# Cross attention by spectra and a mixture of experts on one core: sums of rows folded twice, the router's logits in column groups, the logistic map on ScalarE, and bodies in another order

## The chip, the core and the metric

The kernel runs on one NeuronCore of a Trainium2 chip. The metric is the device time of one execution in microseconds. A core has five engines with a queue of instructions each, and each works its queue in order: TensorE (PE; its weight loads are shown as PEld), VectorE (DVE), ScalarE (ACT), GpSimd (POOL) and SyncE (SP, which here only issues DMAs). They wait for each other through semaphores.

## The reference

```python
xn = layernorm(x)                                   # x: (32, 512, 512)
s = sigmoid(norm(xn, axis=-1))
for _ in range(10):
    s = 3.9 * s * (1 - s)
q = xn * (1 + 0.1 * (s - 0.5)) * (1 + 0.1 * wave)   # wave: by position
Q, K, V = q @ Wq.T + bq, mem @ Wk.T + bk, mem @ Wv.T + bv     # mem = scale * ctx
F = fft over the 512 positions, each times a filter
x1 = x + ifft(hamilton(hamilton(F(Q), F(K)), F(V))).real      # quaternion products
t = layernorm(layernorm(x1)) * gamma + beta         # 16384 tokens
logits = t @ gate.T                                 # 8 experts, softmax, top 1
slot = rank within the expert, at most 1024 kept
out = x1 + layernorm(x1) + weight * (gelu(t @ wi[e]) @ wo[e])
```

## The kernel before

It has two stages. The first works sequence by sequence (32 of them), the second expert by expert.

**First stage.** For a sequence, the 512 rows of the normalised `x` and of the context are folded (rows n and n + 256 added and subtracted), so that the even and the odd frequencies each need a transform over 256 rows. On TensorE `dft` (L404) takes one of eight units of 128 features (four of the context, w = 0, four of q, w = 1): for even and odd, two float32 matmuls of 256 columns each. A float32 matmul stands in the trace as two passes, each with its own weight load. `project` (L420) multiplies the spectra by the weights: k = 0 and 3 are q in float32, the other four are K and V as three float32r products of high and low parts; each k has two halves, s = 0 (real) and s = 1 (imaginary), and fills one of two PSUM pairs. ScalarE copies the real half out (`real_part` L638), and for even frequencies the row of the two real bins (`real_bin` L645). VectorE brings them into a form for quaternion products (`convert` L913, which frees the PSUM pair), multiplies (`products` L943, two operations of 2048 elements a partition; `sums` L963) and forms spectra again (`back_to_parts` L976). The two real bins of a sequence go through DRAM to 16 partitions, are multiplied on GpSimd (`real_bins` L785) and come back. TensorE's `inverse` (L459) goes back to positions, VectorE adds the residual (`add_even` L990, `add_odd` L1010), and the result lies in `rows`.

Then the router: TensorE turns the rows (`turn` L481), ScalarE copies each block of 128 tokens out of PSUM (`token_block` L662), TensorE takes logits with the block as the weight and 8 columns moving (`logits` L494, four a sequence), and VectorE picks the expert (`choose` L1022) and, once TensorE has the ranks (`ranks` L505) and ScalarE the exponentials (`exps` L670), the slot (`place` L1039). GpSimd scatters the rows (`scatter` L821).

Statistics: ScalarE sums rows and squares (`row_sum`, `square_sum`, L569 to L584), for x and, later, for the tokens (`sums_x2`, `squares_x2`). GpSimd makes the rest in small operations of 128 x 4, each waiting for the one before: `mean_of` (L727), `stats1` (L733: variance, norm, sigmoid, the ten steps of the logistic map as three operations each, and the scale and bias of q: 45 steps and the mean), `stats2` (L761, 11 steps for the tokens). `q_of` (L609) on ScalarE applies q's scale; `choose` and `base_of` (L653, which writes x1 + layernorm(x1)) wait for all of `stats2`.

What sets the order is written out by hand: each engine has a `body` (L381 SP, L518 PE, L676 ACT, L846 POOL, L1060 DVE) which is run once a sequence and calls the steps of up to four sequences in a fixed order. A body's b is counted so that a step for sequence b - 3 works on an older sequence than one for b. On GpSimd it is stats2(b - 4), stats1(b - 1), real_bins(b - 2), scatter(b - 4), mean2(b - 3), mean1(b). On SP, the loads of x, of the context and of the residual, the four DMAs of the real bins and the store of the output stand in one queue.

**Second stage** (`experts` from L1109). Each group of 512 tokens is gathered from the slots, normalised, turned and split; matmuls in three float32r products run against the experts' weights. The first group is gathered in one DMA (L1160), and the first `up` (L1221) waits for all four of its blocks.

## Time and profile before

| | |
|---|---|
| median of 3 runs | 3581.08 us (3577.95 to 3581.91) |
| the profiled execution | 3578.17 us, span 3576.3 us |
| busy, share of the span | PE 97%, PEld 74%, DVE 72%, ACT 42%, POOL 52% |
| mean granted clock of TensorE | 0.984 |
| first stage, second stage | to 2121 us (the first gather), from there to the end |

The span runs from the first to the last instruction. Busy times of one engine are joined where instructions overlap; the duration of a matmul in the trace holds its latency, so the pace of a stream is read from one start to the next.

### The profile page before, as it was taken

The page shows a single profiled execution, that of the slowest core. Times are in us where ns is not written, and L with a number is a line of the kernel's source. Part 1 is how long each engine was busy: PE and PEld are TensorE (multiplying, and loading weights), DVE is VectorE, ACT ScalarE, POOL GpSimd, SP SyncE. Part 2 cuts the span into 40 slices and gives each one's busy share as a digit, 9 for nine tenths or more (in the row PEclk, how much of TensorE's full clock was granted, in tenths as well). Part 3 has the DMA queues.
Part 4 walks back from the last instruction along what each step waited for, and adds up shares of the span by engine and source line. Part 5 has one row for each costly group of instructions (what it writes and reads, how often), then busy time and mean ns, then how long its engine had stood idle before and what let it go on. Part 6 is the DMA issues. An engine that isn't in the chain of part 4 may idle for free. (4 is left out here: it accounts for less than half of the span.)

```text
span 3576.3 us, 48219 instructions
## 1 busy us (share of the span) xinstructions
PE 3452.6 (97%) x15056; PEld 2631.2 (74%) x15056; DVE 2559.9 (72%) x3536; ACT 1513.5 (42%) x2598; POOL 1845.3 (52%) x2985
## 2 busy tenths in 40 slices
PE   6999999999999999999999949999999999999998
PEld 4677776777776777766777638888888888888886
DVE  3999999999999999989999944444444444444443
ACT  4444545455454544545445333333333333333332
POOL 4788888888888888888888630000000000000000
PEclk8999999999999999999999969999999999999999
DMA  5422221222112221222221223333333333333331
GB/s 186 161 84 80 78 69 59 71 83 71 59 59 71 83 71 59 83 71 71 71 71 60 72 71 106 107 115 119 118 120 120 119 118 107 106 107 119 108 109 42
DMA packets 223387, 326.67 MB, mean 91 GB/s; under 512 B 36832, under 2 KB 102624, under 8 KB 223232
## 3 DMA queue, kind: packets, MB, share of 16 engines
q1 hardware_dynamic: 207904, 307.97, 25.4%
q0 software_dynamic: 15360, 16.99, 1.4%
q8 instruction: 86, 1.41, 0.2%
q14 instruction: 37, 0.30, 0.0%
HBM read 256.82 MB, written 101.97 MB: 100 GB/s over the span
## 5 line engine op out<-in xcount | busy, mean ns | idle before, releaser
L1196 POOL TENSOR_TENSOR tally<-tally,unit 1x1 f32<-1x1 f32 x16 | 2.9, 182 | 1356.5 <-DVE mixed L1377 1356.5
L1304 ACT ACTIVATE act<-hid_ps 128x512 f32<-128x512 f32 x256 | 153.1, 598 | 801.4 <-PE hid_ps L1235 801.4
L1365 DVE CAST act_h<-act 128x512 fp32r<-128x512 f32 x256 | 109.3, 427 | 527.0 <-ACT act L1304 527.0
L442 PE MATMUL pair<-w_q,q_spec 128*128 128x512 f32 x1024 | 464.8, 597 | 8.3 <-ACT q_spec L627 8.0
L1235 PE MATMUL hid_ps<-tok_h,w_h 128*128 128x512 f32 x1024 | 405.6, 396 | 2.9 <-DVE tok_l L1353 2.4
L1235 PE MATMUL hid_ps<-tok_l,w_h 128*128 128x512 f32 x1024 | 399.6, 390 | 0.0
L1235 PE MATMUL hid_ps<-tok_h,w_l 128*128 128x512 f32 x1024 | 399.2, 390 | 0.0
L1251 PE MATMUL out_ps<-w_l,act_h 128*128 128x512 f32 x1024 | 398.6, 389 | 0.0
L1249 PE MATMUL out_ps<-w_h,act_h 128*128 128x512 f32 x1024 | 398.3, 389 | 0.0
L1250 PE MATMUL out_ps<-w_h,act_l 128*128 128x512 f32 x1024 | 398.3, 389 | 0.0
L1359 DVE TENSOR_TENSOR w_l<-w_raw,w_h 128x2048 fp32r<-128x2048 f32 x128 | 293.4, 2293 | 90.8 <-ACT w_h L1298 90.8
L442 PEld LDWEIGHTS pair<-w_q,q_spec 128*128 128x128 f32 x1024 | 190.3, 191 | 213.3 <-issue 209.0
L416 PE MATMUL xt_ps<-fwd,c_fold 128*128 128x256 f32 x1024 | 249.1, 393 | 35.5 <-ACT x_tok_t L667 21.2
L643 ACT ACTIVATE re<-pair 128x512 f32<-128x512 f32 x192 | 113.0, 589 | 400.9 <-PE pair L442 400.3
L416 PEld LDWEIGHTS xt_ps<-fwd,c_fold 128*128 128x128 f32 x1024 | 197.8, 196 | 80.1 <-issue 29.5
L1298 ACT ACTIVATE w_h<-w_raw 128x2048 fp32r<-128x2048 f32 x128 | 244.5, 1911 | 9.3 <-PEq L280 9.3
L416 PE MATMUL xt_ps<-fwd,q_fold 128*128 128x256 f32 x1024 | 228.0, 381 | 12.8 <-DVE q_fold L871 12.8
L442 PE MATMUL pair<-w_vh,c_high 128*128 128x512 f32 x512 | 221.5, 433 | 5.3 <-DVE s L934 5.3
L416 PEld LDWEIGHTS xt_ps<-fwd,q_fold 128*128 128x128 f32 x1024 | 195.5, 191 | 41.0 <-DVE q_fold L871 13.2
L1235 PEld LDWEIGHTS hid_ps<-tok_h,w_h 128*128 128x128 f32 x1024 | 192.7, 188 | 42.6 <-DVE tok_l L1353 2.7
L442 PE MATMUL pair<-w_kh,c_high 128*128 128x512 f32 x512 | 223.6, 437 | 0.0
L1235 PEld LDWEIGHTS hid_ps<-tok_l,w_h 128*128 128x128 f32 x1024 | 192.6, 188 | 41.1
(177 smaller groups left out, 8344.4 us busy)
## 6 DMA issues: line engine op xcount, KB each, us to landing
w_raw<-in_L_ffn_wi SPq DMA_DIRECT2D x128, 512.0 KB, 3.4
w_raw<-in_L_ffn_wo SPq DMA_DIRECT2D x128, 512.0 KB, 4.5
w_raw<-in_x SPq DMA_DIRECT2D x32, 1024.0 KB, 5.1
w_raw<-in_ctx SPq DMA_DIRECT2D x32, 1024.0 KB
x_res<-in_x SPq DMA_DIRECT2D x31, 1024.0 KB, 5.2
out<-x_res SPq DMA_DIRECT2D x31, 1024.0 KB, 4.3
slots<-rows SPq DMA_DIRECT2D x4, 4160.0 KB, 17.0
got<-slots SPq DMA_DIRECT2D x16, 1040.0 KB, 7.6
```

What stands on the lines that cost most here:

```text
L416: last = nc.tensor.matmul(ps[:, eo * 256:eo * 256 + 256], folded[:, eo, t, u * P:(u + 1) * P], fwd[:, t, eo, :], start=(t == 0), stop=(t = ...
L442: last = nc.tensor.matmul(pair[k % 2][:, s, :], spec[:, c, tile * 256 + s * P:tile * 256 + (s + 1) * P], w[:, c, :], start=(c == 0 and n = ...
L643: nc.scalar.activation(re_buf[k % 2][:], pair[k % 2][:, 0, :], ACT.Copy).then_inc(re_ready, 1)
L1196: nc.gpsimd.tensor_tensor(tally[:], tally[:], unit[:], ALU.add).then_inc(tallied, 1)
L1235: last = nc.tensor.matmul(hid_ps[i % 2][:], a[:, c, :], b[:, c, :], start=first_, stop=last_)
L1249: nc.tensor.matmul(out_ps[t][:], ah, oh, start=(i == 0), stop=False)
L1250: nc.tensor.matmul(out_ps[t][:], al, oh, start=False, stop=False)
L1251: last = nc.tensor.matmul(out_ps[t][:], ah, ol, start=False, stop=(i == ISTEPS - 1))
L1298: nc.scalar.activation(w_h[k % RING][:], w_raw[k % 2][:], ACT.Copy).then_inc(wh_ready, 1)
L1304: nc.scalar.activation(act32[i % 2][:], hid_ps[i % 2][:], ACT.Gelu).then_inc(gelu, 1)
L1359: v.tensor_tensor(w_l[k % RING][:], w_raw[k % 2][:], w_h[k % RING][:].bitcast(f32), ALU.subtract).then_inc(wl_ready, 1)
L1365: v.tensor_copy(act_h[i % 4][:], act32[i % 2][:]).then_inc(ah_ready, 1)
```

## The change

- The sum of the rows is folded once more (rows n and n + 128 of it), in place and then into `q_fold` or `c_fold`; the even frequencies are ordered as multiples of four first, then the rest. A unit of `dft` has two matmuls of 128 columns for the even and two of 256 for the odd frequencies. `FOLD` = 4 counts two more VectorE operations for each fold.
- The logits are taken the other way round: the gate is the weight (padded to 32 columns) and 256 tokens move, one group of 32 columns of the array for each quarter of the features; ScalarE copies the four partial results out (`logits_out`), and four small matmuls with a 0/1 matrix add and turn them (`logits_turn`), into `odd_ps`.
- The sigmoid's exponential and the ten steps of the map go to ScalarE: each step is one square, `y' = (-3.9 y + centre)^2`, and waits for the one before. GpSimd's `stats1` is cut in three: up to the norm (7 steps), `start1` (2), `scales1` (5).
- `real_bins` does the same products in 15 steps, where there were 27.
- All five bodies have a new order. On ScalarE `decay` stands ahead of `token_block(b - 3, 3)`. On SP the store comes last; at the second last sequence the residual load and the real bins' DMAs of the last one are put ahead of the store.
- The weights of K and V are scaled and split in one operation each (two for four on ScalarE), after the first spectra.
- The first group of the experts is gathered in four DMAs, and its steps wait block by block.

```diff
...
-                        for eo in range(2):
-                            for t in range(2):
-                                last = nc.tensor.matmul(ps[:, eo * 256:eo * 256 + 256],
-                                                        folded[:, eo, t, u * P:(u + 1) * P], fwd[:, t, eo, :],
-                                                        start=(t == 0), stop=(t == 1))
+                        even = ps[:, 0:256].rearrange("p (s h j) -> p h s j", s=2, h=2)
+                        for h in range(2):
+                            nc.tensor.matmul(even[:, h], folded[:, 0, h, u * P:(u + 1) * P], fwd_e[:, h],
+                                             start=True, stop=True)
+                        for t in range(2):
+                            last = nc.tensor.matmul(ps[:, 256:512], folded[:, 1, t, u * P:(u + 1) * P], fwd_o[:, t],
+                                                    start=(t == 0), stop=(t == 1))
...
+                    def logits(b, h):
+                        if not on(b):
+                            return
+                        pe.wait_ge(g_ev, b * 4 + 2 * h + 2)
+                        if h == 0:
                             pe.wait_ge(unfold, b * UNF + UNF)
                         for c in range(CB):
+                            last = nc.tensor.matmul(even_ps[32 * c:32 * c + 32, h * 256:h * 256 + 256], gate_w[:, c, :],
+                                                    x_tok_t[:, :, c, :], start=True, stop=True, tile_position=(0, 32 * c))
                         last.then_inc(logit_mm, 1)
+
+                    def logits_turn(b):
+                        if not on(b):
+                            return
+                        pe.wait_ge(logit_ev, b + 1)
+                        for t in range(ROWT):
+                            o = LOGITS + t * EXPERTS
+                            last = nc.tensor.matmul(odd_ps[:, o:o + EXPERTS], parts[:, t * P:(t + 1) * P], chosen[:],
+                                                    start=True, stop=True)
+                        last.then_inc(logit_ready, 1)
...
                     def body(b, p):
...
+                        project(b - 1, 1, 1)
                         logits(b - 3, 0)
+                        dft(b, 0, 0)
                         logits(b - 3, 1)
+                        project(b - 1, 2, 0)
+                        dft(b, 0, 1)
                         project(b - 1, 2, 1)
                         project(b - 1, 3, 0)
+                        logits_turn(b - 3)
+                        project(b - 1, 3, 1)
+                        dft(b, 0, 2)
+                        ranks(b - 3)
+                        dft(b, 0, 3)
                         inverse(b - 2, 0, 0)
+                        dft(b, 1, 0)
+                        project(b - 1, 4, 0)
+                        project(b - 1, 4, 1)
+                        inverse(b - 2, 0, 1)
+                        project(b - 1, 5, 0)
+                        project(b - 1, 5, 1)
+                        inverse(b - 2, 1, 0)
+                        dft(b, 1, 1)
+                        inverse(b - 2, 1, 1)
+                        dft(b, 1, 2)
+                        dft(b, 1, 3)
+                        project(b, 0, 0)
+                        turn(b - 2, p, 0)
+                        project(b, 0, 1)
+                        turn(b - 2, p, 1)
+                        project(b, 1, 0)
+                        turn(b - 2, p, 2)
+                        turn(b - 2, p, 3)
...
+                    def decay(b):
+                        if not on(b):
+                            return
+                        act.wait_ge(stat1, b * STAT1 + 8)
+                        nc.scalar.activation(map_e[:], norm1[:], ACT.Exp, scale=-1.0).then_inc(mapped, 1)
+
+                    def logistic(b):
+                        if not on(b):
+                            return
+                        act.wait_ge(stat1, b * STAT1 + 10)
+                        nc.scalar.activation(map_y[0][:], map_s[:], ACT.Square,
+                                             bias=const["minus_half"][:, 0:1]).then_inc(mapped, 1)
+                        for n in range(1, MAP_STEPS):
+                            act.wait_ge(mapped, b * MAPPED + 1 + n)
+                            nc.scalar.activation(map_y[n % 2][:], map_y[(n - 1) % 2][:], ACT.Square,
+                                                 bias=const["centre"][:, 0:1], scale=-R_MAP).then_inc(mapped, 1)
...
                         real_part(b - 2, 2)
                         real_bin(b - 2, 2)
+                        logits_out(b - 4)
+                        base_of(b - 4, p)
                         spectrum(b - 1, 0, 1)
                         real_part(b - 2, 3)
+                        spectrum(b - 1, 0, 2)
+                        exps(b - 4)
+                        spectrum(b - 1, 0, 3)
                         real_part(b - 2, 4)
+                        context_high(b - 1)
                         spectrum(b - 1, 1, 0)
+                        spectrum(b - 1, 1, 1)
+                        spectrum(b - 1, 1, 2)
                         real_part(b - 2, 5)
                         spectrum(b - 1, 1, 3)
                         sums_x(b)
                         token_block(b - 3, 0)
+                        squares_x(b)
+                        real_part(b - 1, 0)
                         sums_x2(b - 3, 1 - p)
                         token_block(b - 3, 1)
+                        real_bin(b - 1, 0)
+                        squares_x2(b - 3, 1 - p)
+                        token_block(b - 3, 2)
+                        decay(b)
+                        token_block(b - 3, 3)
+                        real_part(b - 1, 1)
+                        real_bin(b - 1, 1)
+                        logistic(b)
+                        spectrum(b, 0, 0)
+                        q_of(b)
...
                     def body(b, p):
                         stats2(b - 4, p)
-                        stats1(b - 1)
                         real_bins(b - 2)
                         scatter(b - 4, p)
+                        mean1(b)
                         mean2(b - 3)
-                        mean1(b)
+                        stats1(b)
+                        start1(b)
+                        scales1(b)
...
-                        for eo, op in ((0, ALU.add), (1, ALU.subtract)):
-                            v.tensor_tensor(dst[:, eo], src[:, 0:2], src[:, 2:4], op).then_inc(ready, 1)
+                        v.tensor_tensor(dst[:, 1], src[:, 0:2], src[:, 2:4], ALU.subtract).then_inc(ready, 1)
+                        v.tensor_tensor(src[:, 0:2], src[:, 0:2], src[:, 2:4], ALU.add).then_inc(ready, 1)
+
+                    def fold_again(b, src, dst, ready):
+                        dve.wait_ge(ready, b * FOLD + 2)
+                        v.tensor_tensor(dst[:, 0, 0], src[:, 0], src[:, 1], ALU.add).then_inc(ready, 1)
+                        v.tensor_tensor(dst[:, 0, 1], src[:, 0], src[:, 1], ALU.subtract).then_inc(ready, 1)
...
                     def body(b, p):
+                        convert(b - 2, 0)
+                        products(b - 3, 5)
+                        convert(b - 2, 1)
+                        sums(b - 3, 5)
+                        back_to_parts(b - 3, 1)
+                        products(b - 2, 1)
+                        choose(b - 4, p)
+                        folds_q(b - 1)
+                        convert(b - 2, 2)
+                        place(b - 4, p)
+                        sums(b - 2, 1)
+                        convert(b - 2, 3)
+                        products(b - 2, 2)
+                        add_even(b - 3, 1 - p, 0)
                         folds_c(b)
+                        add_odd(b - 3, 1 - p, 0)
+                        convert(b - 2, 4)
+                        sums(b - 2, 2)
+                        add_even(b - 3, 1 - p, 1)
+                        add_odd(b - 3, 1 - p, 1)
+                        context_low(b - 1)
+                        back_to_parts(b - 2, 0)
+                        convert(b - 2, 5)
+                        products(b - 2, 4)
                         sums(b - 2, 4)
...
                     def body(b):
+                        real_store(b - 3)
+                        real_out(b - 2)
+                        load_c(b)
                         real_spread(b - 2)
+                        load_res(b - 3)
+                        real_gather(b - 2)
                         load_x(b)
-                        real_gather(b - 2)
-                        load_c(b)
                         store(b - 3)
-                        real_store(b - 2)
-                        load_res(b - 2)
-                        real_out(b - 1)
...
```

## Rows read from the trace of the kernel before

**Rows 1.** Stages: length, busy us of PE, PEld, DVE, ACT, POOL, clock, DMA share, GB/s.

```profile
1000.00:1063.55 63.55, 62.39 (x271) 44.70 (x271) 58.21 (x85) 30.54 (x65) 56.02 (x91) 1.00 0.20 67
```

**Rows 2.** VectorE's timeline: L1044, once a sequence, the first and the thirtieth.

```profile
195.47 0.17 DVE L1044 TENSOR_REDUCE denom<-e_over 128x4 f32<-128x32 f32 x1
...
2035.20 0.18 DVE L1044 TENSOR_REDUCE denom<-e_over 128x4 f32<-128x32 f32 x1
```

**Rows 3.** VectorE's timeline: a product and the sums behind it (start, us, what).

```profile
1001.71 2.28 DVE L957 TENSOR_TENSOR prod<-s 128x2048 f32<-128x2048 f32 x1
1003.91 1.22 DVE L969 TENSOR_TENSOR prod<-prod 128x1024 f32<-128x1024 f32 x1
1005.05 1.21 DVE L971 TENSOR_TENSOR prod<-prod 128x1024 f32<-128x1024 f32 x1
1006.30 0.69 DVE L973 TENSOR_TENSOR s<-prod 128x512 f32<-128x512 f32 x1
1006.91 0.68 DVE L974 TENSOR_TENSOR s<-prod 128x512 f32<-128x512 f32 x1
```

**Rows 4.** VectorE's waits from 500 to 1900 us: total, times, longest.

```profile
DVE q_fold L871 <- ACT w_raw L615: 57.0, 22, 2.6
DVE s L931 <- ACT real_row L651: 30.8, 27, 1.5
DVE logit L1031 <- POOL rows L782: 7.1, 16, 0.4
```

**Rows 5.** TensorE's timeline: passes of 512 (float32r), 256, 128 and 8 columns.

```profile
1031.20 0.40 PE L442 MATMUL pair<-w_kl,c_high 128*128 128x512 f32 x1
1031.43 0.39 PE L442 MATMUL pair<-w_kh,c_high 128*128 128x512 f32 x1
...
1042.73 7.07 PE L416 MATMUL xt_ps<-fwd,q_fold 128*128 128x256 f32 x32
1049.63 1.88 PE L476 MATMUL odd_ps<-r_spec,inv 128*128 128x512 f32 x4
...
1055.28 1.09 PE L490 MATMUL xt_ps<-eye,rows 128*128 128x128 f32 x8
1056.21 0.96 PE L501 MATMUL even_ps<-gate_g,x_tok_t 128*128 128x8 f32 x8
1057.02 3.68 PE L442 MATMUL pair<-w_q,q_spec 128*128 128x512 f32 x8
```

**Rows 6.** GpSimd's timeline: statistics of tokens, beside VectorE's work and in the tail.

```profile
1001.93 2.97 POOL L774 TENSOR_TENSOR tt<-tt,minus_half 128x4 f32<-128x4 f32 x1
...
1005.26 1.06 POOL L776 TENSOR_TENSOR tt<-tt 128x4 f32<-128x4 f32 x1
...
2105.16 1.04 POOL L774 TENSOR_TENSOR tt<-tt,minus_half 128x4 f32<-128x4 f32 x1
...
2108.79 0.20 POOL L782 TENSOR_TENSOR rows<-neg,rows 128x4 f32<-128x4 f32 x1
```

**Rows 7.** ScalarE's timeline: a real part, the exponential, q_of, a row sum.

```profile
1012.20 0.58 ACT L643 ACTIVATE re<-pair 128x512 f32<-128x512 f32 x1
...
1013.58 0.21 ACT L674 ACTIVATE e_over<-over 128x32 f32<-128x32 f32 x1
...
1034.24 2.94 ACT L615 ACTIVATE w_raw<-w_raw,q_bias,q_scale 128x512 f32<-128x512 f32 x4 [6.75 <-POOL q_bias L759]
...
1055.94 0.63 ACT L576 ACTIVATE unused<-rows 128x512 bf16<-128x512 f32 x1 [2.58 <-DVE rows L1018]
```

**Rows 8.** TensorE's timeline: head, tail, entry of the expert stage (in brackets the wait).

```profile
50.78 9.30 PE L442 MATMUL pair<-w_q,q_spec 128*128 128x512 f32 x16 [7.29 <-ACT q_spec L627]
...
2087.51 3.75 PE L476 MATMUL even_ps<-r_spec,inv 128*128 128x512 f32 x4 [5.99 <-issue]
...
2130.13 3.97 PE L1218 MATMUL tr_ps<-eye,normed 128*128 128x128 f32 x16 [18.91 <-ACT normed L1279]
2136.49 0.50 PE L1235 MATMUL hid_ps<-tok_h,w_h 128*128 128x512 f32 x1 [2.39 <-DVE tok_l L1353]
```

More of the change, by code:

```diff
@@ L627, in spectrum @@
                         nc.scalar.activation((c_spec, q_spec)[w][:, u, :], xt_ps[u % 2][:], ACT.Copy).then_inc(f1_ev, 1)
+                        if isinstance(b, int) and b == 0 and unit == 7:
+                            high_weights()
                     def context_high(b):
@@ L812, in real_bins @@
-                            c.wait()
-                            for s in range(2):
-                                c.step(tv(real_t[:, s, 1:4], real_t[:, s, 1:4], signs[:], ALU.mult))
-                            c.wait()
-                            c.step(tv(real_v[:], real_t[:, :, 0], real_t[:, :, 1], ALU.add))
-                            c.step(tv(real_t[:, :, 2], real_t[:, :, 2], real_t[:, :, 3], ALU.add)); c.wait()
-                            c.step(tv(to[:], real_v[:], real_t[:, :, 2], ALU.add))
+                            for d in range(4):
+                                a_, r0 = left[:, 0, d:d + 1, :], right[:, 0, d:d + 1, :]
+                                o = real_t[:, :, d].rearrange("q s k e -> q s (k e)")
+                                i0 = bass.AP(a_.tensor, a_.offset, [list(a_.ap[0]), [32, 2], [0, 4], [1, 8]])
+                                others = ([[8, 8], [1, 8]], [[16, 4], [-8, 2], [1, 8]], [[32, 2], [-16, 2], [1, 16]], [[32, 2], [-8, 4], [1, 8]])[d]
+                                i1 = bass.AP(r0.tensor, r0.offset, [list(r0.ap[0])] + others)
+                                c.step(tv(o, i0, i1, ALU.mult))
@@ new lines, in real_bins @@
+                            c.wait()
+                            turned = real_t[:, :, 1:4].rearrange("q s d k e -> q s (d k e)")
+                            sg = signs[:]
+                            c.step(tv(turned, turned, bass.AP(sg.tensor, sg.offset, [list(sg.ap[0]), [0, 2], [1, 96]]), ALU.mult)); c.wait()
+                            pairs = real_t[:].rearrange("q s d k e -> q s d (k e)")
+                            c.step(tv(pairs[:, :, 0:4:2], pairs[:, :, 0:4:2], pairs[:, :, 1:4:2], ALU.add)); c.wait()
@@ L1060, in body @@
                     def body(b, p):
-                        folds_c(b)
-                        sums(b - 2, 4)
-                        products(b - 2, 5)
-                        sums(b - 2, 5)
-                        convert(b - 1, 0)
-                        choose(b - 3, 1 - p)
-                        back_to_parts(b - 2, 1)
-                        convert(b - 1, 1)
-                        products(b - 1, 1)
-                        place(b - 3, 1 - p)
-                        convert(b - 1, 2)
@@ L1072, in body @@
-                        sums(b - 1, 1)
-                        products(b - 1, 2)
-                        add_even(b - 2, p, 0)
-                        convert(b - 1, 3)
-                        add_odd(b - 2, p, 0)
-                        folds_q(b)
-                        sums(b - 1, 2)
-                        convert(b - 1, 4)
-                        back_to_parts(b - 1, 0)
-                        products(b - 1, 4)
-                        add_even(b - 2, p, 1)
-                        context_low(b)
@@ L1084, in body @@
-                        add_odd(b - 2, p, 1)
-                        convert(b - 1, 5)
-                    for b in range(6):
+                        convert(b - 2, 0)
[7 more added lines that the diff above has]
+                        convert(b - 2, 2)
@@ L1087, in _ @@
+                        back_to_parts(b - 2, 0)
+                        convert(b - 2, 5)
+                        products(b - 2, 4)
+                        sums(b - 2, 4)
+                    for b in range(7):
                         body(b, b % 2)
-                    with dve.Fori(6, 30, 2) as b:
-                        body(b, 0)
-                        body(b + 1, 1)
-                    for b in range(30, BATCH + 3):
+                    with dve.Fori(7, 29, 2) as b:
+                        body(b, 1)
+                        body(b + 1, 0)
@@ L1092, in _ @@
+                    for b in range(29, BATCH + 4):
                         body(b, b % 2)
@@ L1143, in experts @@
         got_in = [sem(f"got_in{i}") for i in (0, 1)]
+        got_first = [sem(f"got_first{t}") for t in range(GT)]
         wh_ready, wl_ready = sem("wh_ready"), sem("wl_ready")
@@ L1178, in expert @@
                                     rows_of(e + 1, 0)
-                rows_of(0, 0)
+                for t in range(GT):
+                    sp.dma_start(got[0][:, t, :], slots[t * P:(t + 1) * P, :]).then_inc(got_first[t], 16)
                 expert(0, True)
@@ L1223, in up @@
                     n = group(e, g)
-                    if i == 0:
+                    first = isinstance(n, int) and n == 0 and i == 0
+                    if i == 0 and not first:
                         pe.wait_ge(tl_ready, n * CB + CB)
```

250 lines of the change are left out of this document (128 added, 122 removed).

## The prediction

> **What bounds the kernel now.** I read the stretches by stage first: while the sequences run, TensorE is busy for 62.4 of 63.55 us, VectorE for 58.2, GpSimd for 56.0, at a full clock [rows 1]. So TensorE bounds this stage, with VectorE 5 us behind it. Then the spacing of one VectorE line that runs once a sequence: from the first to the thirtieth it takes 2035.20 - 195.47 = 1839.7 us, 63.4 a sequence, 63.5 in the middle [rows 2]. The expert stage behind it keeps its instructions; only its entry changes. The two things that the change must move are therefore the 63.5 us, and the head and tail around the 29 spacings.
>
> **TensorE's part.** A pass of 256 columns comes every 0.216 us (32 of them from 1042.73 to 1049.63), one of 128 columns every 0.116, one of 8 columns every 0.101, which is the weight load's own pace [rows 5]. A float32 matmul is two passes. A transform unit was 8 passes of 256 columns (1.73 us) and becomes 4 of 128 and 4 of 256 (4 x 0.116 + 4 x 0.216 = 1.33): 8 units save 3.2 us a sequence. The logits were 32 passes at 0.101 to 0.106 = 3.3 us. Now they are two halves of 8 passes of 256 columns, 32 output columns wide, and 8 passes of 8 columns that turn them back (0.8). No row shows column groups: if the four run one after another a half costs 8 x 0.216 = 1.7, if they overlap fully a quarter, 0.4. I take 1.2, nearer to the serial row, since the two passes of one group follow each other. TensorE then needs 62.4 - 3.2 - 3.3 + 0.8 + 2.4 = 59.1 us (57.5 to 60.1).
>
> **VectorE's part.** Its waits in the window of 1400 us (22 sequences) are 57.0, 30.8 and 7.1 us [rows 4], 4.3 a sequence and some 0.2 of smaller ones; its own work is 63.5 - 4.5 = 59.0. The second fold adds, for q and for context, two operations of 512 elements at 0.61 (1006.30 to 1006.91, [rows 3]) and a wait of about 0.1 for the first fold: 2 x 1.3 = 2.6. Fewer GpSimd operations beside it may give back 0.2. So VectorE needs 61.4, more than TensorE: it becomes the bound, and the most that the stage can gain is 2.1 us a sequence, if VectorE never waits.
>
> **Where it will wait.** GpSimd's small operations are slow beside VectorE's. L774 starts at 1001.93 and takes 2.97 us, where it takes 1.04 in the tail, when VectorE is idle; it got through 1.0 us after VectorE's product of 1001.71 ended. L776 at 1005.26 takes 1.06 and ends with the sum of 1005.05 [rows 3, 6]. So a GpSimd operation that meets a VectorE operation with two inputs in SBUF ends after it: one step of a dependent chain for each VectorE operation. Free of VectorE the nine steps from L774 to the end of L782 take 3.84 us, two of them powers of 1.04 (2105.16 to 2109.00, [rows 6]): some 0.25 for a plain step with its wait.
>
> The new order makes one chain of these. GpSimd's body is now row means, then the statistics of x (7 steps), the start of the map (2), the scales (5), and only in its next body the statistics of the tokens (11 steps, which `choose` on VectorE and `base_of` on ScalarE wait for). Between them stand ScalarE's exponential and ten squares. Count t from the start of a VectorE body (the `body` that begins with `convert(b - 2, 0)`): products run from t = 1.45 to 5.87 (two of 2.2), sums from 7.2 to 10.9 (1.14, 1.25, 0.6, 0.6), back_to_parts to 12.3, products again from 12.4 to 16.8, then `choose`.
> - The token means wait for ScalarE's four row sums (4 x 0.62, [rows 7]), queued behind a real part (0.58) that waits for `project(b,0,1)`. Behind that projection TensorE has three turns (4 x 0.116 each) and one half of `project(b,1)` (12 float32r passes 0.23 apart, [rows 5]) left, 4.1 us, and its body starts about 4.5 us before VectorE's (its last projection waits for `convert` 5, which ends at 53.3 + 4.0, and 3.6 us of TensorE follow: 60.9 of 65.4; logits_out, below, keeps it from being much later). So the means start at t = -4.5 - 4.1 + 0.8 + 2.5 = -5.3 and end with the product at -3.7.
> - The seven steps of x then end at about t = 2.2: three of them under VectorE's sums, four just before the products.
> - The exponential (0.21, [rows 7]) ends at 2.6. The first map step ends with the first product (3.7), the second, a power, 1 us after the second (6.9).
> - Ten dependent squares: the smallest ScalarE operation is busy 0.21 [rows 7] and a dependent step adds a wait, for which GpSimd's plain steps leave room for 0.06; 10 x 0.27 takes it to 9.6 (0.21 to 0.40 each: 9.0 to 10.9).
> - The five scale steps each wait out one sum or part: 12.2. `q_of` takes 2.9, a real part and a bin 1.4 (1012.20 to 1013.58), logits_out 0.6 like a real part [rows 7]: it ends at 17.2, and TensorE's turn of the logits waits for it by about 2 us.
> - The token statistics start at 12.2. Two steps go under the two products; the rest, from L774 to the end of L782, takes 3.9 with VectorE idle, as in the tail. They end at 20.8.
>
> `choose`, due at 16.8, starts at 20.8: VectorE idles **4.0 us** a sequence. The bounds: nothing if the chain ends by 16.8; 2.6 if the map starts one product earlier; about 6 if the seventh step of x slips behind the first product, which holds the exponential, token block 3 and the bin for `convert` 1 for 1.3 us as well. I take 4.0, because it comes out for every offset of TensorE's body from 3 to 8 us: the products stand as a lock in three places.
>
> The other edits have covers. `decay` stands before token block 3 on ScalarE, so the second half of the logits on TensorE waits some 2 us; TensorE's 59.1 and these two stalls still fit in 65.4, and without that slack would cost 4. `base_of` now holds three spectra and two real parts behind it until t = 24; their users (`convert` 3 at 33) come later. On SP the store is last, so the next real_out and context load wait for `base_of`; GpSimd's real bins (15 steps for 27) end near t = 42, x lands near 48, its sums are due at 49: thin, and worth 1 to 2 us if it fails.
>
> **The sum.** 61.4 + 4.0 = 65.4 against 63.5: +1.9, over 29 spacings +55 us. Head: TensorE's first projection started at 50.78 after 7.3 us of wait for a spectrum behind the scaling of weights on ScalarE [rows 8]; two of the four weight passes go, the rest moves behind the spectra (up to 7), and the first sequence's map loses 31 GpSimd steps of 0.25 for 11 of ScalarE at 0.27 (some 4): -11 (bounds 0 and -16). Tail: the last sequence's residual and bins no longer stand behind a store on SP, for which the last inverse waited 5.99 [rows 8]: -6 (0 to -8). Entry of the experts: the first transposes stand at 2130.13, the first matmul at 2136.49 [rows 8]; four blocks are copied and split between them, of which three now go on beside the matmuls, and the norm starts with a quarter of the rows: -4.5 of the 6.4 (0 to -6). Sum: 55 - 21.5 = +33. The profiled execution took 3578.17 us, its span 3576.3; +33 is 3611.7, and the median of three lies 2.9 above it: **3614 us**.
>
> **Rivals.**
> - *The chain ends in time* (faster). If GpSimd's steps slip in between VectorE's operations more often than the rows show, or the squares are cheap enough, `choose` waits at most 1 us: 61.4 to 62.4 a sequence, -2.1 to -1.1, times 29 and less 21.5: 3499 to 3528. For it: free of VectorE the chain would need about 9 us less. Against: L774 and L776. It decides below a wait of 2.9 us, where head and tail are used up. Chance 0.27.
> - *Half of the stall*, 2.0 to 2.7: 63.4 to 64.1, -3 to +17, less 21.5: 3556 to 3577. Chance 0.12; with 2.8 to 3.1 it is no change, 0.06.
> - *My forecast*, 3.2 to 4.8: 64.6 to 66.2, 3591 to 3638. Chance 0.40.
> - *More is late*: the seventh step slips, or TensorE with its stalls becomes the bound and pushes all behind it. 66.5 to 67.5: 3647 to 3676. Chance 0.15. The Trainium skill, TensorEngine Tiling, Key Properties, says that a change of tiling mode drains TensorE, which speaks against logits put between full-size matmuls; the same section says that tiles run in parallel. By the second a half would cost 0.43 us; by the first, estimated at one pipeline fill, four changes a sequence take back most of it. No run here shows either.
> - That the passes of 128 columns don't get cheaper: TensorE at 62.3 with 4 us of stalls is this last case again.
>
> **Numbers.** Slower 0.40 + 0.15, same 0.06, faster 0.39 (0.2%, 7 us, is what a measurement of this kernel can tell from no change). The forecast's own range is 3591 to 3638. For 8 in 10, 3512 to 3662: it leaves out half of the first rival and half of the last.
>
> **What would show it.** Right: VectorE's first line of `choose` waits some 4 us a sequence for GpSimd's last token statistic, the spacing is near 65.4, TensorE is busy below 95%, with waits before the second half of the logits and before their turn. Wrong: a spacing below 63.5 with VectorE busy over 97%; or a wait of VectorE before `convert` 1, or of TensorE for inputs, as the largest. The passes of 128 columns should stand 0.11 apart, and the first place line before 190 us.

## The result, and the profile after

| | before | after |
|---|---|---|
| median | 3580.79 us (4 runs) | 3682.35 us (4 runs, 3680.82 to 3685.2) |
| ratio | | 1.0287, 95% interval 1.0271 to 1.0303: slower by 101.6 us |
| profiled execution, its span | 3578.17, 3576.3 us | 3685.2, 3683.4 us |
| busy | PE 97%, DVE 72%, ACT 42%, POOL 52% | PE 91%, DVE 71%, ACT 44%, POOL 33% |

The direction was forecast (slower, 0.55), the size was not: 3682 lies above the range's end of 3662.

The spacing first. VectorE's timeline, line L1152, which is the L1044 of [rows 2], the first, the 29th and the last, and behind them the 29th and the last of before; then the stretches, with the columns of [rows 1]:

```profile
193.41 0.19 DVE L1152 TENSOR_REDUCE denom<-e_over 128x4 f32<-128x32 f32 x1 [1.49 <-ACT e_over L759]
...
2101.01 0.17 DVE L1152 TENSOR_REDUCE denom<-e_over 128x4 f32<-128x32 f32 x1
...
2226.55 0.19 DVE L1152 TENSOR_REDUCE denom<-e_over 128x4 f32<-128x32 f32 x1 [1.32 <-ACT e_over L759]
```

```profile
1973.61 0.17 DVE L1044 TENSOR_REDUCE denom<-e_over 128x4 f32<-128x32 f32 x1
...
2112.11 0.18 DVE L1044 TENSOR_REDUCE denom<-e_over 128x4 f32<-128x32 f32 x1 [1.49 <-ACT e_over L674]
```

```profile
500.00:1900.00 1400.00, 1237.86 (x5400) 827.07 (x5399) 1237.55 (x1811) 712.74 (x1557) 741.05 (x966) 0.98 0.20 65
1000.00:1068.30 68.30, 59.41 (x264) 39.62 (x262) 60.47 (x89) 34.63 (x77) 37.53 (x48) 1.00 0.19 62
```

28 spacings take 1907.6 us, 68.13 each; before, the same 28 took 63.50 each. That is 28 x 4.63 = +129.6. The last three intervals to the 32nd line shrank from 138.5 to 125.5 (-13.0), the first line came 2.1 earlier, and from the 32nd line to the first `up` (at 2245.37) it is 18.8 in place of 24.4 (-5.6). Together +108.9, against +107.1 in the spans. In a body of 68.3 us at a full clock both big engines have work for about 60: neither is the bound any more, and the question is what both wait for. The waits from 500 to 1900 us (20.5 bodies), VectorE's as in [rows 4] and TensorE's (total, times, longest), and below them TensorE's only one before:

```profile
DVE logit L1139 <- POOL rows L881: 73.8, 20, 3.7
DVE s L1039 <- ACT real_row L727: 58.0, 31, 3.3
DVE rows L1125 <- PE odd_ps L529: 9.8, 7, 1.5
```

```profile
PE even_ps L529 <- DMA r_spec<-bins_out: 58.5, 21, 3.0
PE even_ps L554 <- ACT x_tok_t L746: 28.8, 11, 3.0
PE odd_ps L564 <- ACT x_tok_t L753: 25.8, 21, 1.3
PE xt_ps L467 <- ACT c_spec L703: 17.0, 20, 0.9
PE pair L495 <- ACT q_spec L703: 15.3, 20, 0.8
PE xt_ps L467 <- ACT x_tok_t L746: 15.1, 21, 0.7
```

```profile
PE xt_ps L416 <- ACT x_tok_t L667: 18.5, 17, 1.5
```

VectorE waits 3.7 us at `choose`, near the forecast (4.0), and 2.8 more for the real bins of converts 0 and 1. TensorE waits 7.8 a sequence; before it was 0.8. The largest, 2.8 at the first inverse, had no place in the prediction: the inverse needs `r_spec`, whose first row `real_store` brings, and on SP that DMA stands behind `store`, which waits for `base_of`. SP's timeline shows both go out together, 45 us after the real bins had been ready, and TensorE's shows the inverse right after the landing:

```profile
1145.09 0.40 SPq L396 DMA_DIRECT2D out<-x_res  x1
1146.08 0.25 SPq L371 DMA_DIRECT2D r_spec<-bins_out  x1
```

```profile
1150.00 2.92 PE L529 MATMUL even_ps<-r_spec,inv 128*128 128x512 f32 x3 [2.82 <-DMA r_spec<-bins_out]
```

GpSimd's and ScalarE's part of the chain in one body (the steps that [rows 6, 7] show for before are among them):

```profile
1122.20 3.12 POOL L835 TENSOR_TENSOR norm<-st,half 128x4 f32<-128x4 f32 x1
...
1134.06 2.25 POOL L872 TENSOR_TENSOR tt<-tt,eps 128x4 f32<-128x4 f32 x1
1136.38 2.93 POOL L873 TENSOR_TENSOR tt<-tt,minus_half 128x4 f32<-128x4 f32 x1
...
1141.90 0.21 POOL L881 TENSOR_TENSOR rows<-neg,rows 128x4 f32<-128x4 f32 x1
```

```profile
1127.84 0.30 ACT L679 ACTIVATE map_y<-map_s,minus_half 128x4 f32<-128x4 f32 x1 [0.37 <-POOL map_s L845]
1128.17 2.93 ACT L683 ACTIVATE map_y<-map_y,centre 128x4 f32<-128x4 f32 x9
```

Three of GpSimd's steps take 2 to 3 us because they stand under a product of VectorE (at 1122.2, 1133.95, 1136.16). The seventh step of x is one of them. A square takes 0.33 with its wait. This is one of two kinds of body. In it, and in nine more of the 21 between 500 and 1900 us, the seventh step ends under the second product, and VectorE waits 1.3 us at convert 0 and 0.8 at convert 1. In the other 11 the seventh step starts only when both products are over, and VectorE waits 3.3 us at convert 1, whose bin stands on ScalarE behind `decay`. GpSimd's, ScalarE's and VectorE's timelines of such a body:

```profile
1055.86 1.01 POOL L835 TENSOR_TENSOR norm<-st,half 128x4 f32<-128x4 f32 x1
```

```profile
1056.90 0.21 ACT L673 ACTIVATE map_e<-norm 128x4 f32<-128x4 f32 x1 [3.32 <-POOL norm L835]
```

```profile
1059.05 0.42 DVE L1039 TENSOR_TENSOR s<-re,pair 128x256 f32<-128x256 f32 x1 [3.33 <-ACT real_row L727]
```

### The profile page after: what moved, and what is told of

It reads as the page before. It is cut to its first block and busy times, and to the rows that moved or that the text cites. A ratio compares the mean times of both kernels' runs of the same rounds, so it can differ in the third digit from the quotient of the medians.

```text
span 3683.4 us, 46646 instructions
## 1 busy us (share of the span) xinstructions
PE 3369.1 (91%) x14800; PEld 2480.5 (67%) x14800; DVE 2629.8 (71%) x3664; ACT 1632.0 (44%) x2980; POOL 1232.2 (33%) x1608
## 5 line engine op out<-in xcount | busy, mean ns | idle before, releaser
L529 PE MATMUL even_ps<-r_spec,inv 128*128 128x512 f32 x256 | 145.5, 697 | 80.5 <-DMA r_spec<-bins_out 66.9
L1368 PEld LDWEIGHTS out_ps<-w_l,act_h 128*128 128x128 f32 x1024 | 192.2, 188 | 39.9
L1366 PEld LDWEIGHTS out_ps<-w_h,act_h 128*128 128x128 f32 x1024 | 192.2, 188 | 40.0
L1367 PEld LDWEIGHTS out_ps<-w_h,act_l 128*128 128x128 f32 x1024 | 192.2, 188 | 39.9
L1352 PEld LDWEIGHTS hid_ps<-tok_h,w_l 128*128 128x128 f32 x1024 | 192.9, 188 | 38.3
```

Of the source, the lines that this page charges most:

```text
L529: last = nc.tensor.matmul(ps[:], inv[:, tile, s, t * P:(t + 1) * P], r_spec[:, tile, s].rearrange("p c e -> p (c e)"), start=(s == 0), sto ...
L1352: last = nc.tensor.matmul(hid_ps[i % 2][:], a[:, c, :], b[:, c, :], start=first_, stop=last_)
L1366: nc.tensor.matmul(out_ps[t][:], ah, oh, start=(i == 0), stop=False)
L1367: nc.tensor.matmul(out_ps[t][:], al, oh, start=False, stop=False)
L1368: last = nc.tensor.matmul(out_ps[t][:], ah, ol, start=False, stop=(i == ISTEPS - 1))
```

## The experiments

The theory after the result: two waits in one loop, the token statistics behind the map on GpSimd (3.7) and `real_store` behind the store (2.8).

**Run 1, the order on SP.** At the end of the stage the edit also moves the last residual load.

```diff
-real_store(b - 3)
 real_out(b - 2) ... load_x(b)
+real_store(b - 2)
 store(b - 3)
```

> The changed kernel with one edit: on SP the DMA that brings the real bins back (real_store, of sequence b - 2) is issued before the store that waits for base_of, not behind it. Theory (two waits in one loop: the token statistics behind the map on GpSimd, and real_store queued behind a store that waits for base_of): the first inverse of a sequence no longer waits 2.8 us for r_spec, the spacing of the place line falls from 68.2 to about 65.4, the price that the prediction had, and the time to about 3600 us (28 x 2.8 less than 3682); choose still waits 3.5 to 4 us. Rival A (the GpSimd chain alone sets the spacing and TensorE's wait is slack): the wait of the inverse goes, its time turns up as another wait on TensorE, spacing and time stay at 68.2 and 3682. Rival B (the fall of the granted clock after that wait is what costs): time falls by more than 81 us, to about 3570.

3681.82 us, ratio to before 1.0284 (1.0267 to 1.0302): no change. The wait of the inverse is gone, its time is back elsewhere on TensorE, as rival A said:

```profile
PE odd_ps L566 <- ACT x_tok_t L755: 51.9, 10, 5.2
PE even_ps L556 <- ACT x_tok_t L748: 46.3, 21, 4.2
```

```profile
DVE s L1041 <- ACT real_row L729: 36.5, 11, 3.3
```

The turn of the logits needs `logits_out`, which stands on ScalarE behind `q_of`, which needs the map; the second half of the logits needs token block 3, which stands behind `decay`. VectorE's wait for the bin is left in 11 bodies, in which the seventh step again ends behind both products; in the ten between them it ends at 2.3 of VectorE's body, and the wait is gone. The store's order was a wait, not the cause.

**Run 2, choose later.**

```diff
-choose(b - 4, p)
 folds_q(b - 1)
+choose(b - 4, p)
```

> The changed kernel with one edit: on VectorE choose stands behind folds_q, so that the four folds (3.6 us) fill the wait for the token statistics. Theory (the loop runs through base_of, the store and real_store, and VectorE's wait at choose is only a part of it): no gain. GpSimd's last steps now fall under four folds, one step for each, and end about 2 us later, base_of and the store with them: spacing 68 to 70.5, time 3680 to 3745 us. Rival (VectorE's own work and its wait at choose set the spacing): 1.7 to 3.6 us a sequence less, 3580 to 3635 us.

3713.29 us, 1.0369 (1.0352 to 1.0387): slower, as the theory said. VectorE's wait at `choose` halves (35.4 us in 20), and `base_of` on ScalarE waits 5.4 a sequence where it waited 3.7.

**Run 3, both.**

> Both edits: real_store ahead of the store on SP, and choose behind folds_q on VectorE. Theory: with the loop through SP cut, the folds now do fill the wait; VectorE needs some 60.5 us and waits about 2 at choose and 1 elsewhere: spacing 62.5 to 64, time 3525 to 3565 us, below the kernel before (3581). Rival (the wait at choose is only moved, since GpSimd gets one step through for each fold): spacing as with the first edit alone, 65.4, 3600 us.

3689.15 us, 1.0305 (1.0288 to 1.0322). Both missed. The place line stands 68.3 apart, TensorE waits 2.5 a sequence for token block 3 and 1.0 for `choose` at `ranks`.

**Run 4, a shorter chain.**

```diff
-R_MAP, MAP_STEPS = 3.9, 10
+R_MAP, MAP_STEPS = 3.9, 4
```

Six of the ten squares are left out.

> The changed kernel with four steps of the logistic map in place of ten: six dependent squares of ScalarE are left out, 6 x 0.33 = 2.0 us of the chain that GpSimd's scales and then the token statistics wait for. Theory: the scales start 2.0 us earlier, more of the token statistics slip in before VectorE's products, choose waits some 2 us in place of 3.7, and base_of, store and inverse come as much earlier: spacing 66.2 to 66.8, time about 3632 us (3620 to 3645). Rival A (the spacing hangs on transfers or TensorE and its clock, the chain is slack): no change, 3682. Rival B (VectorE's products are a lock, so that steps come free only after them whenever the chain starts): less than 0.5 us a sequence, 3670 or more.

3632.22 us, 1.0144 (1.0127 to 1.0161): the theory's number. That it is so to the microsecond is luck, since `choose` still waits 2.5 us and not the theory's 2. Cutting 2.0 us of ScalarE's squares takes 1.6 off the spacing (66.5), although ScalarE is busy for half of the time. So the chain of statistics is in the loop. Together with run 1 this gives the second theory: TensorE, which works in order, closes the loop at whichever of its steps needs the chain first.

**Runs 5 to 7, ScalarE's order.**

```diff
+token_block(b - 3, 3)
 decay(b)
-token_block(b - 3, 3)
...
+logits_out(b - 3)
 q_of(b)
-logits_out(b - 4)
```

> The changed kernel with two edits of ScalarE's order: token block 3 ahead of decay, and logits_out (of sequence b - 3) ahead of q_of, not behind it. New theory, after the store's order gave nothing: the chain of GpSimd and ScalarE holds TensorE, not only VectorE, because ScalarE waits in order for decay and for q_of with the router's copies behind them; the second half of the logits waits 1.4 us on average (11 of 21 bodies), their turn 1.2, and where one of TensorE's waits is taken away (the inverse's 2.8) these grow until the spacing is the same. So with these two edits alone the waits on x_tok_t go, and TensorE still waits at the inverse for r_spec, which hangs on base_of: some gain, spacing 66.5 to 68, time 3630 to 3680 us. Rival (only VectorE's wait at choose counts, TensorE's waits are slack): 3682, no change.

3652.64 us, 1.0202 (1.0185 to 1.022): as expected, 30 us less than the changed kernel. With run 1's edit as well:

> The two edits of ScalarE's order and real_store ahead of the store. New theory: now no wait of TensorE hangs on the chain, neither at the logits, nor at their turn, nor at the inverse; only VectorE's choose still waits for it, 3.7 us. This is the state that the prediction reckoned with: spacing 64.5 to 65.5, time 3580 to 3605 us, with the clock near full. Rival A (only VectorE's wait counts): 3682. Rival B (one of the three waits was the whole cause): the same time as with the ScalarE edits alone.

3667.73 us, 1.0247 (1.023 to 1.0264): missed, and 15 us above the run without that edit. The three waits are gone, and a fourth has grown: `ranks`, which needs `choose` (1.1 us a body in run 5, 3.8 here).

```profile
PE odd_ps L580 <- DVE onehot L1147: 80.2, 21, 4.8
PE xt_ps L469 <- ACT c_spec L705: 28.3, 21, 1.4
```

```profile
DVE s L1041 <- ACT real_row L729: 59.7, 21, 2.9
```

The second line is the next transform, whose spectrum stands on ScalarE behind `base_of`. The third is VectorE's: in every body it waits 2.8 us at convert 1 for the bin behind `decay`. And with run 2's edit too:

> All of it: ScalarE's two edits, real_store ahead of the store, and choose behind folds_q on VectorE. New theory: the folds fill most of VectorE's wait; it waits about 2 us at choose in place of 3.7, and base_of on ScalarE comes 2 us later: spacing 62.5 to 64, time 3525 to 3570 us, under the kernel before (3581). Rival (base_of, later by these 2 us, holds the spectra behind it on ScalarE and TensorE for them, as it did where choose alone was moved): spacing 65 or more, 3590 to 3650.

3687.01 us, 1.0303 (1.0286 to 1.0321): missed, and by more than the rival said. A later `choose` is a later `ranks` (90.1 us in 21) and a later `base_of`.

**Runs 8 to 10, no step of TensorE behind the chain.** Run 9, on top of run 6 (the engine stands ahead of each line):

```diff
 PE:  dft(b, 0, 3); inverse(b - 2, 0, 0)
+PE:  ranks(b - 3)
 DVE: sums(b - 2, 1); convert(b - 2, 3)
+DVE: place(b - 4, p)
 ACT: spectrum(b - 1, 0, 3); exps(b - 4)
+ACT: base_of(b - 4, p)
 ACT: real_part(b - 1, 1); real_bin(b - 1, 1)
+ACT: decay(b)
```

> The order of the earlier run with ScalarE's two edits and real_store first, and three more: on TensorE ranks behind the first inverse, on VectorE place behind convert 3, on ScalarE base_of behind the last context spectrum and the real bin for convert 1 ahead of decay. Third theory: the loop is closed by TensorE, which works in order and waits for the chain wherever one of its steps needs the result (ranks waited 3.8 us for choose and the next transform 1.35 us for a spectrum behind base_of once the three other waits were gone); the price that the prediction gave, VectorE's work plus its wait at choose, holds only if no step of TensorE waits for the chain. Here none does: VectorE 60.2 + 3.7 at choose + under 1 elsewhere = 64 to 65, time 3560 to 3590 us. Rival (one more wait takes the place, as each time so far): 67 or more, 3655 to 3685.

3625.54 us, 1.0128 (1.0111 to 1.0145), spacing 66.1: between the two. The mechanism fits the theory, since VectorE has one large wait left, but that wait is 4.7 and not 3.7. The run also takes the bin of convert 1 from behind `decay`, so it doesn't tell whether TensorE's waits or that one held run 6:

```profile
DVE logit L1141 <- POOL rows L883: 93.9, 20, 5.6
```

VectorE's work of 60.5 and this wait make 65.2 of the 66.1. This is near the prediction's sum (61.4 + 4.0), and it took seven moved steps to reach the state that the sum took for granted. Run 8, with `folds_q` and convert 2 ahead of `choose` as well:

> The same, and on VectorE the four folds of q and convert 2 ahead of choose (5 us of work in place of the wait). Third theory: nothing waits for the chain; VectorE's work of 60.2 us with about 1 us of waits sets the spacing: 61 to 62.5, time 3480 to 3525 us, 55 to 100 under the kernel before. Rival (GpSimd's steps, now under folds, end later, and choose waits still, or TensorE for it): 64 or more, 3560 or more.

3647.59 us, 1.0173 (1.0136 to 1.0209), four executions from 3625 to 3653: missed, and in the rival's range; TensorE waits 1.7 a sequence at `ranks`, which is one half of the rival. `choose` itself no longer waits, and the chain comes out at its other end, `base_of`, the store, the load of the next residual into the same buffer:

```profile
DVE rows L1117 <- DMA x_res<-in_x: 67.9, 21, 4.0
DVE q_fold L968 <- ACT w_raw L693: 46.0, 21, 4.0
```

> The last kernel with four steps of the logistic map in place of ten (six squares of ScalarE left out, 2 us of the chain). Third theory: the chain is off the loop, so the 50 us that the same cut gave in the changed kernel don't come: within 10 us of the kernel with ten. Rival (the chain still sets the spacing): 40 to 55 us less.

Run 10: 3610.69 us, 37 less: the chain is still in the loop, nearer to the rival.

**Runs 11 and 12, the residual.** On top of run 8: `base_of` ahead of `exps`, convert 2 ahead of `folds_q`, `ranks` behind `dft(b, 1, 0)`, and on SP

```diff
 real_out(b - 2); load_c(b)
+store(b - 4)
 real_spread(b - 2); load_res(b - 3); real_gather(b - 2); load_x(b); real_store(b - 2)
-store(b - 3)
```

> The decoupled order (the run in which choose stands behind q's folds and convert 2 and no step of TensorE waits for the chain) had one loop left: base_of, the store of its result, the load of the next residual into the same buffer (5.0 and 6.1 us to landing), the first addition on VectorE, which waited 3.2 us for it. Here base_of stands ahead of the exponential (1.3 us earlier), and on SP the store stands behind the context load and right ahead of the residual load, which then has the DMA engines for itself; convert 2 goes ahead of the folds (which waited 0.9 to 4 us for q_of), and ranks one transform later. Theory: the residual's wait falls from 3.2 to 0 to 1.5 us and q_of's to under 1: spacing 62 to 64, time 3510 to 3575 us, below the kernel before (3579). Rival (the residual's load stays the end of the loop, since the store and the load still follow each other): 65 or more, 3600 or more.

3587.32 us, 1.0023 (1.0013 to 1.0033), spacing 64.8: slower than the theory and faster than the rival had it. The residual's wait is gone; the one left is convert 2, for a real bin that ScalarE makes behind `q_of` (70.3 us in 22).

> The same, and on VectorE the context's folds (3.6 us) ahead of the first residual addition, so that the residual's load has 3.6 us more; on TensorE the second pair of inverses one transform later each, since their inputs come later. Theory: no wait of VectorE for the residual is left; spacing 61 to 63, time 3480 to 3545 us. Rival (TensorE now waits for the additions at the second inverses, and VectorE for TensorE at convert): as the run before or slower.

3644.84 us, 1.0186 (1.0169 to 1.0203): the rival. TensorE waits 2.7 us a sequence for an addition, at the second inverse of the even frequencies, and VectorE 5.3 for a real bin.

**Runs 13 to 16, what is left.** Run 11's order, and on ScalarE

```diff
 logits_out(b - 3)
+real_part(b - 1, 2)
+real_bin(b - 1, 2)
 q_of(b)
```

> The order that was level with the kernel before (3587), and on ScalarE the real part and real bin of projection 2 ahead of q_of, so that convert 2 no longer waits behind it (2.2 to 5.3 us a body, 3.3 on average). If the chain still holds the loop: the wait moves to the folds, which need q_of itself (it ends 1.4 us before those bins): 1 to 1.5 us a sequence less, 3545 to 3560 us, under the kernel before. If VectorE's own 60.3 us of work now set it: 3 us a sequence less, 3500. If it only moves on: 3580 to 3590.

> The kernel just named with four steps of the map in place of ten (six squares of ScalarE left out, 2.0 us of the chain). If the chain still holds the loop: 40 to 56 us less than the kernel just named. If VectorE's work does: within 15 us of it.

3532.72 us, 0.987 (0.9855 to 0.9885), which beats both kernels and lies between two of its cases, 12 us better than "the chain still holds the loop" had it; and 3483.81 us with four map steps, 48.9 less, which says that it does hold it. The waits of VectorE in the first, and the stretch from 500 to 1900 us in each:

```profile
DVE logit L1141 <- POOL rows L883: 33.5, 19, 1.8
...
500.00:1900.00 1400.00, 1304.96 (x5832) 879.31 (x5831) 1336.70 (x1963) 764.35 (x1656) 872.20 (x1044) 1.00 0.21 72
```

```profile
500.00:1900.00 1400.00, 1336.21 (x5976) 904.17 (x5975) 1376.19 (x1999) 750.60 (x1581) 909.75 (x1080) 1.00 0.21 72
```

With ten steps the spacing is 63.0 and VectorE still waits 1.8 at `choose`: the chain. With four it is 61.3, VectorE busy 98% of the time: now its own work is the bound, at the 61.4 that the prediction gave it. Of the 46 us that the first gains on the kernel before, the spacing gives 28 x 0.49 = 14; the last three intervals, 117.6 in place of 138.5, give more.

> The fastest order with the whole map, and convert 3 (1.33 us) ahead of choose on VectorE, where it waits 1.75 us for the token statistics. If the chain up to choose is what is left: 1.2 us a sequence less, spacing 61.6, about 3498 us (3490 to 3510), near the kernel with four map steps (3484). If the residual's load, which has lost this 1.33 us of cover between choose and the first addition, or TensorE at its ranks takes its place: 3520 to 3535, no gain.

3530.75 us, 0.9858 (0.9842 to 0.9875): the second answer. The wait at `choose` falls to 0.4, and the residual's comes in its place:

```profile
DVE rows L1117 <- DMA x_res<-in_x: 30.7, 22, 1.7
DVE logit L1141 <- POOL rows L883: 8.3, 19, 0.4
```

With the whole map the chain is left at both of its ends, and a second residual buffer, which might free it, was not tried.

**Run 14, the ends alone**, in the kernel before: at the last sequence `real_store` and `load_res` ahead of `store`, and the first group in four DMAs.

> The kernel before with the change's two edits outside the repeated bodies alone: on SP the last sequence's real bins and residual load ahead of the store, and the experts' first group gathered in four DMAs with its steps waiting block by block. The prediction's terms: -6 (0 to -8) and -4.5 (0 to -6), so about -10.5 and 3568 us. If the terms only showed because the bodies around them changed: no difference, 3579.

3565.12 us, 0.9959 (0.9945 to 0.9972): 14.0 less, interval 10 to 20. The last interval is 23.4 in place of 29.7, and from the last place line (2110.57) to the first `up` (2129.51) it is 18.9 in place of 24.4. Both terms stand by themselves.

## Why the prediction was wrong in size

**The step that failed is the paragraph of covers**: "TensorE's 59.1 and these two stalls still fit in 65.4". The waits of TensorE were priced at zero because they fitted into the slack of the sum's own result. They were 7.8 us a sequence and not 4, and they filled it (60.2 busy and 7.8 waiting of 68.1). The last pass of TensorE's turns starts 0.5 to 1.2 us before VectorE's body in the 21 bodies from 500 to 1900 us, where the walk had TensorE's next body begin "about 4.5 us before VectorE's". The row sums stand on ScalarE behind TensorE's work, so the token means start at t = -1.3 to -2.0 and not at -5.3, and the seventh step of x ends at 4.5 in 10 of the bodies and at 7.0 in 11, and not at 2.2. `decay` and the bin of convert 1 stand behind that step. So a wait of 2.8 comes on top of the 3.7, to which the sum gave nothing: of the 58.0 us that VectorE waits for bins, 44.9 are at convert 1, behind `decay`, and 13.1 at convert 0, whose bin stands behind a token block that waits 1.85 for TensorE's turn.

The prediction had this case, "about 6 if the seventh step of x slips behind the first product"; measured are 3.7 + 2.8 = 6.5. It set the case aside because 4.0 came out "for every offset of TensorE's body from 3 to 8 us". Run 13 shows how narrow that was: in 21 bodies the token means start at t = -3.8 to -4.1, and the seventh step ends at 2.3; in one they start at -3.5, and it ends at 7.0. That TensorE's waits are what made it late is read from these traces; no run moved `decay` or the row sums alone.

The term of 2.8, over 28 spacings 78 us, is more than the whole gap between 3614 and 3682. VectorE's work between its waits was 0.3 smaller than the 61.4, a wait of 0.5 for an inverse was added, and the ends gave -20.7 where -21.5 was forecast.

**Its first cause was seen by half.** "On SP the store is last, so the next real_out and context load wait for `base_of`" left out `real_store`, which opens SP's next body and which an inverse waits for. But run 1 shows that adding it would have been the right number for a wrong reason: without this wait the time is the same. What sets the spacing is the chain, statistics of x, ten squares, scales, token statistics, up to the first step that needs a result of it. Beside `choose`, whose wait the prediction priced, the runs showed eight such steps: the bin of convert 1, the second half of the logits, their turn, `ranks`, the transform behind `base_of`, the inverse, the folds, the residual. Runs 4 and 15 show the chain itself: 2.0 us of it were worth 50 and 49 us.

**Point by point.**
- *VectorE's need*: forecast 61.4. In run 15, where it is the bound, 61.3. Right.
- *TensorE's need*: forecast 59.1; 58.7 in run 13 at a full clock. Right. The passes of 128 columns stand 0.11 apart (four in 0.45), as the prediction said.
- *The stall at choose*: forecast 4.0, measured 3.7, partly by luck. The start of the walk was 3 to 4 us late, squares took 0.33 and not 0.27, and VectorE had already waited 2.2 to 3.3 at its converts before it came to `choose`. From the start of its body `choose` starts at 21.3 in the one kind of body and at 23.8 in the other, where 20.8 was forecast. One of the signs of being wrong, a wait before convert 1, is there, though not as the largest.
- *The logits in column groups*: forecast 1.2 a half, out of bounds of 0.4 and 1.7. TensorE's timeline has a half at 1126.15 and the next stream 0.57 later:

```profile
1126.15 0.64 PE L554 MATMUL even_ps<-x_tok_t,gate_w 128*32 128x256 f32 x8
1126.72 0.50 PE L495 MATMUL pair<-w_vh,c_high 128*128 128x512 f32 x1
```

 The four groups overlap almost fully: two passes of 256 columns alone would take 0.43. The prediction set this against the Trainium skill, TensorEngine Tiling, where Key Properties has both tiles that run in parallel and a drain at a change of mode: the trace agrees with the first, and leaves 0.14 us at most for the second, for going in and out once; the prediction's estimate, that the changes take back most of the gain, was too high.
- *The head*: forecast -11, measured -2.1 at the place line. The forecast is there: the first projection starts at 38.27 in place of 50.78 [rows 8], and the third sequence's at 149.14 where the kernel before had

```profile
167.05 3.60 PE L442 MATMUL pair<-w_q,q_spec 128*128 128x512 f32 x8
```

 But the new order puts the router's steps of the first sequence 44 us behind that and not 28. The measuring line moved; that what the head gained comes back at the other end, where the last three intervals are 13.0 shorter, fits the sum, but no run tests it.
- *Tail and entry*: forecast -6 and -4.5; the last interval fell by 6.1, the entry by 5.6, and run 14 gives 14.0 for the two alone. Right.
- *The rivals*: the chain did not end in time. "More is late" named the right side, up to 3676, and in "the seventh step slips" the mechanism of most of the missing 2.8; it had a chance of 0.15.

## What to carry to other kernels

A wait that is put into a queue has as many prices as there are steps behind it on that engine, and each can close the loop: follow the late result to every reader, on every queue, before one of them is priced. Work taken off a busy engine into a dependent chain is paid by the chain's length, not by its busy time, so shorten the chain or give each of its results something to stand behind. And where a wait that is taken away leaves the time unchanged, shorten the common chain once (run 4) before going on to the next wait.

## What the runs showed that was not expected

A wait of TensorE can have a second price. After 2.84 us without work, the inverse at 1081.55 ran at half the clock, 3.78 us for four passes that take 1.88 at the full one. The stretch behind the wait and the one after it (columns as in [rows 1]; the clock is third from the end):

```profile
1081.50:1085.00 3.50, 3.45 (x4) 1.51 (x5) 3.33 (x5) 0.00 (x0) 0.00 (x0) 0.50 1.02 305
...
1088.00:1100.00 12.00, 12.00 (x51) 9.19 (x50) 11.97 (x15) 0.60 (x1) 10.98 (x15) 1.00 0.02 5
```

0.50 is 1.2 of 2.4 GHz. From 500 to 1900 us nine of the 21 first inverses ran in whole or in part at this level, behind waits of 2.20 to 2.90 us; the other twelve ran at the full one behind waits of 2.72 to 2.99, so the length of the wait alone doesn't decide it. Over a spacing TensorE is busy 60.2 us in the changed kernel, 61.4 in run 1 and 58.7 in run 13, with the same matmuls in each and a mean granted clock of 0.98, 0.95 and 1.00. So a part of the cost, 1.5 to 2.7 us a sequence, stood in TensorE's busy time and in none of its waits. It can be a part of why run 1 gave nothing; that was not tried by itself.
